# The start of an eight-core transformer kernel and the order of its calls rearranged

## The diff under test

The layer norm's inverse root (`inverse_root`) now comes ahead of all else in GpSimd's prologue, and only weight chunk 0 is split there. Chunks 1 to 3 are split by calls in the slots (`first_weights_high`, `first_weights_low`), and so are all rotary tables (`table`), of which one is made in each slot. The table input comes in four transfers, one for each tile, in place of one. ScalarE rounds the first input tile (`round_input(0)`) right after chunk 0. The loops of ScalarE, VectorE, GpSimd and TensorE have new orders and offsets, and the bank numbers are new; of `JOBS`, which follows TensorE's loop, the diff here shows nothing. The slots run from -7 and 10 further at the end, where `causal_add` is now called 12 slots behind. The arithmetic is the same.

```diff
@@ -53,8 +53,8 @@
 STEPS = DEPTH * NT
 CAUSAL = STEPS - 1
-DRAIN = 5
-SLOTS = range(-4, STEPS + DRAIN)
+DRAIN = 15
+SLOTS = range(-7, STEPS + DRAIN)
 WCH = 4
 LATE = NT - 1
@@ -78,52 +78,52 @@
 BANKS = 4
-BANK = {"Q": (0, 1,),
-        "K": (0, 1,),
-        "PT": (0, 1,),
-        "MIX": (1, 3, 2, 0,),
-        "GATE": (1,),
+BANK = {"Q": (2, 1,),
+        "K": (2, 1,),
+        "PT": (2, 0,),
+        "MIX": (3, 2, 0, 1,),
+        "GATE": (3,),
         "VALUE": (2,),
-        "OUT": (0,),
+        "OUT": (2,),
         "U": (0, 3,),
         "ROWS": (1,),
         "A_QKV": (3,),
-        "A_SCORES": (3,),
+        "A_SCORES": (1,),
         "A_PT": (3,),
-        "A_MIX": (3,),
+        "A_MIX": (0,),
         "A_OUT": (1,),
-        "MEAN": (2,),
-        "VAR": (2,),
-        "SPREAD": (0,),
-        "ATTN": (2,)}
+        "MEAN": (0,),
+        "VAR": (0,),
+        "SPREAD": (1,),
+        "ATTN": (0,)}
 JOBS = []
 for s in SLOTS:
...
@@ -215,7 +215,8 @@
         i_bank = [pj[0], pj[1], ring[0], ring[1]]
-        s_norm, s_tabs, s_masks, s_x, s_aw = (sem(n) for n in ("s_norm", "s_tabs", "s_masks", "s_x", "s_aw"))
+        s_norm, s_masks, s_x, s_aw = (sem(n) for n in ("s_norm", "s_masks", "s_x", "s_aw"))
+        s_tab = [sem(f"s_tab{t}") for t in range(NT)]
         s_wst = [sem(f"s_wst{n}") for n in range(2)]
         s_wvo = [sem(f"s_wvo{n}") for n in range(2)]
         s_wf = [sem(f"s_wf{n}") for n in range(2)]
@@ -376,7 +377,7 @@
                 layer = s // NT + 1
                 if (s + 1) // NT + 1 < DEPTH and c % 2 == 0:
                     load_split((s + 1) // NT + 1, (s + 1) % NT, c // 2)
-                if c == 1 and s % NT == 0 and layer + 1 < DEPTH:
+                if c == 3 and s % NT == NT - 1 and layer + 1 < DEPTH:
                     load_rotary(layer + 1)
                 if s < 2:
                     for k in range(3 * c, 3 * c + 3) if s == 0 else ():
@@ -390,27 +391,33 @@
                 if s == NT and c == 3:
                     sp.dma_start(aw_sb[:], aw).then_inc(s_aw, 16)
+            def load_table(t):
+                sp.dma_start(tab_sb[:, :, t], tabs[:, :, t]).then_inc(s_tab[t], 16)
+
             sp.dma_start(x_sb[:], x).then_inc(s_x, 16)
+            for half in range(2):
+                load_split(0, 0, half)
             sp.dma_start(eye[:], eyes).then_inc(s_norm, 16)
-            for c in range(2):
-                for half in range(2):
-                    load_split(0, c, half)
-            sp.dma_start(tab_sb[:], tabs).then_inc(s_tabs, 16)
+            for half in range(2):
+                load_split(0, 1, half)
             load_rotary(0)
+            load_table(0)
             for c in range(2, WCH):
                 for half in range(2):
                     load_split(0, c, half)
+                load_table(c - 1)
             sp.dma_start(mask_sb[:], masks).then_inc(s_masks, 16)
             sp.dma_start(eye_b[:], eyes_b).then_inc(s_masks, 16)
+            load_table(3)
             load_rotary(1)
             for half in range(2):
                 load_split(1, 0, half)
             for s in SLOTS:
-                load_pieces(s - 2, 1)
-                load_pieces(s - 2, 2)
-                load_pieces(s - 2, 3)
-                duplicate_rows(s - 3)
-                load_pieces(s - 1, 0)
+                load_pieces(s + 7, 0)
+                load_pieces(s + 7, 1)
+                duplicate_rows(s + 6)
+                load_pieces(s + 7, 2)
+                load_pieces(s + 7, 3)
             for t in range(NT):
                 sp.wait_ge(a_done, t + 1)
@@ -453,7 +460,7 @@
                 layer, t = n // NT, n % NT
                 if layer == 0:
-                    pool.wait_ge(s_tabs, 16)
+                    pool.wait_ge(s_tab[t], 16)
                 pool.wait_ge(s_qsc[layer % 2], 16 * (layer // 2 + 1))
                 if layer >= 2:
@@ -505,30 +512,36 @@
                 for layer, c in weight_chunks(s):
                     split_low(layer, c)
-            def next_rotary(s):
-                if s >= 0 and s + NT < STEPS:
-                    rotary(s + NT)
-
-            split_low(0, 0)
-            split_low(0, 1)
+            def table(n):
+                if not valid(n):
+                    return
+
+                rotary(n)
+
+            def first_weights_low(n, c):
+                if n:
+                    return
+
+                split_low(0, c)
+
             pool.wait_ge(s_power, 1)
             pool.wait_ge(i_rstd, 1)
             inverse_root(dev_r[:], dev_v[:]).then_inc(i_rstd, 1)
-            for t in range(NT):
-                rotary(t)
-            split_low(0, 2)
-            split_low(0, 3)
+            split_low(0, 0)
             for s in SLOTS:
-                turn(s + 3, 1)
-                next_weights_low(s + 3)
-                join(s + 3, 1)
-                normalise(s + 3)
-                probabilities(s + 2)
+                deviations(s + 1)
+                first_weights_low(s + 4, 2)
                 turn(s + 4, 0)
-                next_rotary(s + 3)
-                deviations(s + 1)
+                first_weights_low(s + 4, 3)
+                first_weights_low(s + 5, 1)
                 join(s + 4, 0)
+                turn(s + 4, 1)
+                join(s + 4, 1)
+                table(s + 5)
+                normalise(s + 4)
+                probabilities(s + 3)
+                next_weights_low(s + 4)
         @block.scalar
@@ -654,6 +667,12 @@
                 for layer, c in weight_chunks(s):
                     split_high(layer, c)
+            def first_weights_high(n, c):
+                if n:
+                    return
+
+                split_high(0, c)
+
             def round_input(n):
                 if n >= NT:
@@ -718,46 +737,48 @@
                     act.wait_ge(ring_filled, filled(("A_OUT", n - 2, 0)))
                 nc.scalar.activation(a_o[:, t % 2, :], bank_of(job)[:, 0:P], ACT.Copy).then_inc(a_o_ready, 1)
-            for c in range(WCH):
-                split_high(0, c)
+            split_high(0, 0)
+            round_input(0)
             act.wait_ge(s_norm, 16)
             nc.scalar.activation(eye_r[:], eye[:], ACT.Copy).then_inc(s_eye_r, 1)
             act.wait_ge(s_zero, 1)
             nc.scalar.activation(warm[:, 1:2], warm[:, 0:1], ACT.Exp)
-            round_input(0)
             for s in SLOTS:
+                gelu(s - 2, 0)
+                gelu(s - 2, 1)
+                gelu(s - 2, 2)
+                values_out(s - 1, 0)
+                rows_out(s)
+                values_out(s - 1, 1)
+                warm_exp(s - 1)
+                input_high(s + 2)
+                exponentials(s)
+                causal_exp(s + 2)
+                next_weights_high(s + 1)
+                causal_pT(s + 1)
+                queries(s + 1, 0)
+                square(s + 2, 0)
+                queries(s + 1, 1)
+                square(s + 2, 1)
+                copy_out(s + 2, 0)
+                first_weights_high(s + 2, 3)
+                keys(s + 1, 0)
+                centred_squares(s - 1)
+                keys(s + 1, 1)
+                square(s + 2, 2)
+                causal_qkv(s + 3)
+                first_weights_high(s + 3, 1)
+                causal_mixed(s)
+                probabilities_high(s, 0)
+                probabilities_high(s, 1)
+                square(s + 2, 3)
                 copy_out(s + 2, 1)
                 mixed_out(s, 0)
                 mixed_out(s, 1)
+                first_weights_high(s + 3, 2)
                 mixed_out(s, 2)
                 mixed_out(s, 3)
-                gelu(s - 1, 0)
-                causal_pT(s + 2)
-                gelu(s - 1, 1)
-                gelu(s - 1, 2)
-                values_out(s, 0)
-                warm_exp(s)
-                values_out(s, 1)
-                rows_out(s + 1)
-                input_high(s + 3)
-                exponentials(s + 1)
-                causal_qkv(s + 4)
-                queries(s + 2, 0)
-                queries(s + 2, 1)
-                square(s + 3, 0)
-                square(s + 3, 1)
-                copy_out(s + 3, 0)
-                keys(s + 2, 0)
-                keys(s + 2, 1)
-                square(s + 3, 2)
-                centred_squares(s)
-                causal_exp(s + 3)
-                probabilities_high(s + 1, 0)
-                probabilities_high(s + 1, 1)
-                causal_mixed(s + 2)
-                square(s + 3, 3)
-                next_weights_high(s + 3)
             nc.scalar.activation(warm[:, STEPS + 2:STEPS + 3], warm[:, 0:1], ACT.Silu)
@@ -1043,41 +1064,41 @@
             for s in SLOTS:
+                norms(s, 5)
+                norms(s, 6)
+                input_low(s + 1)
+                causal_bias(s + 1)
+                norms(s, 7)
+                norms(s, 8)
+                residual(s - 2)
+                sums(s - 1)
                 reciprocals(s - 1)
                 rope(s + 1, 0)
-                residual(s - 2)
```

(130 more changed lines are left out.)

## What the kernel has to compute

```python
xn = layernorm(x)
s = causal_attention(xn, qkv_w, out_w, out_b)        # one head of width 128, all 512 tokens
y = xn
for i in range(6):
    t = shift_tokens(y)                              # the upper 64 channels come from the token before
    q, k, v = split(t @ Wqkv[i])                     # 128 -> 3 * 1024
    q, k = l2norm(q) * q_scale[i], l2norm(k) * k_scale[i]
    q, k = rotary(q, +scale), rotary(k, 1 / scale)   # cos and sin tables by position
    a = softmax(mask(8 * q k^T)) v                   # own window and the one before
    y = a @ Wo[i] + y
    t = shift_tokens(y)
    h, g = split(layernorm(t) * ln_g[i] + ln_b[i]) @ W1[i] + b1[i]
    y = (h * gelu(g)) @ W2[i] + b2[i] + shifted input
return x + s * silu(y)
```

## Where the time went without the edit

| | |
|---|---|
| time, median of 3 runs | 495.37 us (494.18 to 496.91) |
| the profiled execution's own time | 493.12 us |
| its span on the slowest core; on all cores | 491.3 us; 484.4 to 491.3 us |
| TensorE (PE) busy | 445.1 us, 91% |
| VectorE (DVE) busy | 408.5 us, 83% |
| ScalarE (ACT) busy | 382.1 us, 78% |
| GpSimd (POOL) busy | 325.5 us, 66% |
| chain that ended last, by engine | PE 70%, DVE 17%, issue 4%, ACT 4%, DMA 2% |
| PE busy in 0 to 50 us, in 450 to 492 us | 24.2 us, 27.8 us |

### Profiler output for the unedited kernel

One profiled execution on the slowest core, in us unless ns is written; L12 is line 12 of the kernel. 1 busy time (PEld: TensorE's weight loads), 2 busy tenths in 40 slices (PEclk: granted clock), 3 DMA queues, 4 the chain that ended last, 5 costly groups with the idle time before them and its releaser, 6 DMA issues.

```text
span 491.3 us, 16669 instructions; the slowest of 8 cores (484.4 to 491.3 us)
## 1 busy us (share of the span) xinstructions
PE 445.1 (91%) x6454; PEld 371.3 (76%) x6454; DVE 408.5 (83%) x859; ACT 382.1 (78%) x728; POOL 325.5 (66%) x228
## 2 busy tenths in 40 slices
PE   3446999999999999999999999999999999999773
PEld 3234778888788888888878877888888888888663
DVE  2487799999999999999999999899999888875433
ACT  2334678889888889888988987988898798888544
POOL 4667876886886786687688678669767756750100
PEclk9997799999999999999999999999999999999986
DMA  7540212523131341132232123132112310110100
GB/s 136 141 127 13 62 39 76 125 62 82 43 85 51 94 110 40 31 104 61 73 100 60 33 77 109 29 87 58 49 59 72 80 35 17 45 29 22 40 1 21
DMA packets 35212, 31.74 MB, mean 65 GB/s; under 512 B 5952, under 2 KB 34624, under 8 KB 35136
## 3 DMA queue, kind: packets, MB, share of 16 engines
q1 hardware_dynamic: 35136, 30.69, 23.9%
HBM read 18.21 MB, written 0.26 MB: 38 GB/s over the span
## 4 chain that ended last, share of the span: by engine, by line
PE 70%; DVE 17%; issue 4%; ACT 4%; DMA 2%; POOL 1%; SPq 1%; DVEq 0%; ACTq 0%; POOLq 0%
PE ring L1095 28%; PE pj L1095 16%; PE sc L1095 11%; PE ring L1131 8%; DVE norm_v L826 7%; PE ring L1182 4%; DVE mx L862 3%; DVE norm_v L836 3%; DMA wst<-wqk_dram 2%; PE ring L1261 1%; PE ring L1192 1%; DVE ring L928 1%; DVE norm_p L783 1%; SPq L369 1%; ACT mixed L567 1%
## 5 line engine op out<-in xcount | busy, mean ns | idle before, releaser
L472 POOL TENSOR_TENSOR t<-t 128x1024 f32<-128x1024 f32 x48 | 113.8, 2371 | 48.1 <-DVE t L812 48.0
L553 ACT ACTIVATE sq<-pj 128x512 f32<-128x512 f32 x96 | 57.4, 598 | 34.1 <-PE pj L1095 32.0
L812 DVE TENSOR_TENSOR t<-pj,rot 128x512 f32<-128x512 f32 x96 | 66.1, 688 | 14.1 <-ACT sq L553 8.4
L491 POOL TENSOR_TENSOR t<-t,norm_r 128x1024 f32<-128x1024 f32 x24 | 45.7, 1905 | 46.0 <-DVE norm_r L792 40.9
L317 POOL TENSOR_TENSOR t<-raw,rot 128x512 f32<-128x512 f32 x48 | 61.6, 1284 | 7.0 <-ACT raw L562 7.0
L567 ACT ACTIVATE mixed<-ring 128x512 f32<-128x512 f32 x96 | 49.6, 603 | 18.1 <-PE ring L1095 18.1
L1095 PE MATMUL pj<-w_hi,xs_hi 128*128 128x512 f32 x96 | 46.7, 487 | 12.7 <-DVE xs_lo L966 11.7
L826 DVE TENSOR_REDUCE norm_v<-sq 128x32 f32<-128x2048 f32 x24 | 54.6, 2276 | 0.7 <-ACT sq L553 0.6
L1131 PE MATMUL ring<-eye,t 128*128 128x128 f32 x384 | 53.1, 284 | 1.9 <-POOL t L472 1.3
L1095 PE MATMUL ring<-mixed,wvo_sb 128*64 128x128 f32 x768 | 52.5, 279 | 1.6 <-ACT mixed L567 1.0
L501 POOL TENSOR_TENSOR pn<-e,den 128x1024 f32<-128x1024 f32 x24 | 45.7, 1906 | 11.9 <-DVE den L893 11.9
(11 more groups left out here) (124 smaller groups left out, 1057.8 us busy)
## 6 DMA issues: line engine op xcount, KB each, us to landing
x<-rows SPq DMA_DIRECT2D x144, 64.0 KB, 2.0
wst<-wqk_dram SPq DMA_DIRECT2D x48, 128.0 KB, 2.9
wvo_sb<-wvo_dram SPq DMA_DIRECT2D x48, 128.0 KB, 3.4
x<-rows SPq DMA_DIRECT2D x84, 32.0 KB, 1.8
wf_sb<-wf_dram SPq DMA_DIRECT2D x18, 134.5 KB, 3.2
wf_sb<-wf_dram SPq DMA_DIRECT2D x6, 134.0 KB, 3.2
qsc_sb<-qsc_dram SPq DMA_DIRECT2D x6, 128.0 KB, 5.4
tab_sb<-tabs_dram SPq DMA_DIRECT2D x1, 512.0 KB, 7.4
```

What stands on the lines that cost most here:

```text
L472: nc.gpsimd.tensor_tensor(v, v, t2[:, g, :], ALU.add).then_inc(joined.sem, 1)
L491: nc.gpsimd.tensor_tensor(v, v, norm_r[:, n % NORMS, H:2 * H].unsqueeze(2).to_broadcast([P, H, D]), ALU.mult).then_inc(normed.sem, 1)
L553: nc.scalar.activation(sq[:, c // 2, h:h + 512], pj[c % 2][:], ACT.Square).then_inc(squared.sem, 1)
L812: last = nc.vector.tensor_tensor(t1[:, n % 2, g, h:h + 512].rearrange("p (h d) -> p h d", h=heads), bank[:].rearrange("p (h d) -> p h d", ...
```

## Forecast, written ahead of the run

The prediction took TensorE to bound the long middle, with VectorE close behind. It summed 5 us from the start, 0 to 1 from the middle and 0 to 1 lost at the end: 495.4 - 5.4 = 490 us, range 482 to 500.

## On the chip

New time over old: 1.032, so slower.

The changed kernel takes 511.75 us against 494.77 us: 1.032 times as long, with a 95% interval of 1.022 to 1.041. It is slower by 17 us by the medians; one of its four runs (545.40 us) was in a slower state, with a lower clock on the cores of one die, and counts in the median but not in the ratio.

The account below looks back on a forecast made before the run.

Parts of the forecast that it names:

- 0 to 1 us gained: Long middle: TensorE, 49.60 of 50 us busy, bounds the kernel, so a new order there returns 0 to 1 us.
- likeliest case: Whole kernel: faster by over 0.5%, chance 0.60, with 490 us predicted.
- strongest other side: Middle: new VectorE order idles TensorE 0.5 us more in each of 24 slots, about 502 us; slower by over 0.5%: 0.26.
- 6 us earlier, 5 kept: Start: without two waits the first projection starts near 12 us, 6 us earlier; some 5 us reach the end.
- gave back 1 us for chunk 2: Start: about 1 us lost, as chunk 2's transfer comes later and its rounding stands ahead of ScalarE's first squares.
- 0 to 2 us lost: End, after the last layer's output: late `causal_add` delays the last three causal outputs; 0 to 2 us lost.
- a back-and-forth of VectorE and TensorE: End: late `causal_add` makes the last three causal outputs alternate between both engines after the last layer's output; 0 to 2 us.

## Review

### Why the prediction was wrong

It forecast 490 us, faster by about 5 us; the kernel became slower by 17 us, and 511.75 us lies outside its range of 482 to 500 us.

**The main cause.** The new order of the loops sets the steps 18.22 us apart in place of 17.43 us, and 22 distances make 14.0 us of the 18.4 us that core 6 lost (15.7 us of 18.4 us on the mean of the eight cores). The start is not in it: the old loops with the new start alone took 492.38 us, 1.001 times the kernel before (0.997 to 1.005), with 17.43 us between steps. Nor are the new offsets or most of the new banks the larger part: with the calls between the layer's output and the mix put back in relative order on TensorE, VectorE and ScalarE, offsets and all banks but one left new, the distance was 17.61 us, that is 0.61 of the 0.79 us were gone, and the time 499.09 us (ratio 1.016, 1.011 to 1.021). Of the 7.7 us left there against the kernel before, 4.0 are 22 times the 0.18 us still missing (an estimate).

**How the order costs it.** Each engine works its calls in order, and one chain runs through all of them in every step: last layer's output matmul, layer output, norms, residual, sums and rope on VectorE, third projection and probabilities' transposes on TensorE, copy on ScalarE, subtraction on VectorE, mix, and on to the next output matmul. In the kernel before, other matmuls fill the time in which this chain is on other engines. In the new order:

- The second transpose of the probabilities stands too close to the mix (2.13 us from start to start). With groups of scores and the fourth projection put between (2.83 us) the distance fell from 18.22 to 17.88 us and the time to 504.67 us.
- VectorE does the residual ahead of the sums and the rope, and the third projection waits for the rope. With two small operations (0.45 us) of the norms' inverse root left out besides, the distance fell to 17.61 us and the time to 497.97 us. The residual can't be put back alone: behind the first rope, with all else as in the changed kernel, it made the distance 19.16 us and the time 530.67 us, as TensorE's new order has the mean, which needs it, ahead of the third projection.
- ScalarE loads the exponentials' table behind the second copy of the values, after 0.95 us of standing idle, and splits weights between the exponentials and the queries. With both put back on the changed kernel the distance stayed at 18.22 us; with TensorE's and VectorE's stretch put back first, the same two moves took it from 18.00 to 17.61 us. This was a second chain just under the first.

**The middle, "0 to 1 us gained".** This is the step that failed. The prediction read 49.60 us busy of 50 as a floor that a new order can at most scrape, and gave its likeliest case no cost. The same number says that the old order hid nearly every wait for another engine, so that a new one had little to win and much to lose. What the runs showed in place of the gain is a cost of 0.79 us in each step, 14.0 us in all on core 6. The prediction did name a new order that makes TensorE idle as its strongest other side, with 502 us, which was the right kind of loss, but in the wrong place: it expected the shift of the scores to be held up by the squares' reduction, a rope and the maximum, of which only the rope is new ahead of the maximum. The shift isn't held up (on core 6 the maximum ends 0.65 us before TensorE reaches it); the third projection, the key transposes and the mix are.

**The start, "6 us earlier, 5 kept".** The mechanism was right in the main, and the term somewhat too large. On core 0 the first projection began 7.4 us earlier, at 10.78 us in place of 18.19 us. At the second step 3.9 us of the lead were left on the mean of the eight cores, from 1.9 us (core 3) to 5.9 us (core 0). The prediction gave back 1 us for chunk 2 and had no term for chunk 3, which the fourth projection needs. Its transfer can only be sent when chunk 1 has been split and its staging buffer is free: on core 3 ScalarE waited 4.37 us for it and rounded it at 19.81 us, on core 0 it came in time and was rounded at 15.40 us. The second step's input also waits, in VectorE's order, for the first step's chain of norms, in both kernels. The longer distances then used the lead up: by the ninth step the changed kernel was behind, on the same mean. In the old loops the same start was 1.8 us ahead at the second step and 0.8 us at the last, and the time showed no gain.

**The end, "0 to 2 us lost".** The size was about right: from the last layer's output matmul to the end it was 3.3 us more on core 6 (12.4 against 9.1 us), and half of that is the clock. That group of six matmuls took 0.94 us at a granted clock of 1.00 before and 1.62 us at 0.50, the lower of TensorE's two levels (1.2 and 2.4 GHz), in the changed kernel. Where it ran at 0.50 in the kernel before too (cores 0 and 3), the end took 10.8 and 10.6 us, and 10.8 us in the old loops with the new start, against 12.2 to 12.4 us in the changed kernel: some 1.6 us more at the same clock of that group. The one core of the changed kernel where the six took 0.97 us needed 11.9 us.

The mechanism named, a back-and-forth of VectorE and TensorE over the last causal outputs behind the last layer's output, is borne out by rows but not shown as the cause. In the changed kernel all four causal adds come behind that output, in the kernel before only two, and TensorE's last output matmul waits 0.54 us for an add. With the add called 2 slots behind in place of 12 the end still took 12.4 us, and the kernel 510.27 us; but all four adds then still come behind the output, so that this says nothing of the mechanism. TensorE's own calls have moved too: in the kernel before, one causal mix and two small output matmuls follow the layer's output matmul, and ScalarE begins the silu's table load 2.4 us after its start. In the changed kernel the last transposes and two rounds of mix, copy and output follow, and the load begins 5.7 us after it. Timeline of ScalarE on core 6, before and changed:

```profile
481.56 1.28 ACT L763 ACT_TABLE_LOAD   x1
```

```profile
500.04 1.28 ACT L784 ACT_TABLE_LOAD   x1
```

The output matmuls begin at 479.18 and 494.33 us. How the 1.6 us divide was not tried. The 3.7 us between the last step's input and that matmul fit the three to four slots between them at the longer distance (0.79 us each, an estimate), but were not tried either.

**The sum.** The terms of the prediction's sum (5 gained, 0 to 1 gained, 0 to 1 lost) make 5.0 us at their middles, not the 5.4 us that it took off, and its text has 0 to 2 us for the end. Neither changes the outcome.

**What stays open.** The last 0.18 us of each step. In the kernel with all three engines' stretch put back, TensorE still stands 0.19 us in each step before the key transposes, for GpSimd's `normalise`. The new order has both halves of the attention's output ahead of the projections, where the old one has one half behind them, ahead of the key transposes. To put that back was not tried, so it is argued only.

### What to carry to other kernels

In a software pipeline the distance of two steps is the number to read first, from any instruction that comes once in a step: it agreed over the eight cores to some hundredths of a microsecond and counts once for each step, while a better start counts once. An engine that is 99% busy isn't a guard against a new order; look, for each wait of it that the old order hides, at what stands between the producer's input and the consumer, and compare that with the time of the work that fills it. Calls on several engines form a set: putting back one of them can do nothing (ScalarE's alone) or harm (the residual's alone, 19 us), so undo the whole stretch before judging a call. And look in the trace whether an edit moved what it was meant to move: the causal add, called ten slots earlier, still came behind the same output.

### What the runs showed of the hardware

VectorE was busier in the faster kernel (408.5 us against 398.0 us on the slowest cores) with the same 859 instructions. A small operation on 128x32 elements takes 0.17 us, but beside GpSimd it can take as long as GpSimd's own. Timeline of the changed kernel, core 3:

```profile
27.12 2.34 POOL L479 TENSOR_TENSOR t<-t 128x1024 f32<-128x1024 f32 x1 [1.16 <-DVE t L833]
27.16 2.33 DVE L800 TENSOR_SCALAR norm_y<-norm_v 128x32 int32<-128x32 int32 x1
```

Both end at 29.5 us, while the same `norm_y` takes 0.17 us in the middle of the run (262.01 us on core 6), where GpSimd is idle. In the kernel before, another such operation is caught in nearly every step. Timeline of core 6, kernel before:

```profile
251.78 1.27 POOL L449 TENSOR_TENSOR w_lo<-wst,w_hi 128x512 fp32r<-128x512 f32 x1
252.15 0.93 DVE L836 TENSOR_SCALAR norm_v<-norm_v 128x32 f32<-128x32 f32 x1
```

Again both end together, at 253.1 us. This operation took 0.93 us in the median before and 0.17 us in the changed kernel, 19.6 against 4.1 us over its 24 steps on core 6, more than the whole difference of the two totals. Busy time of VectorE is therefore in part time in which it stands. The Trainium skill, page "SBUF — State Buffer", section "SBUF: two separate sides", says that VectorE and GpSimd share a port pair which, for VectorE's instructions in a two-port mode or with two SBUF inputs, one of the two engines holds for a whole instruction while the other blocks. The rows agree with the blocking; the mode of these operations is not in the trace.

The table load took 1.28 us wherever it stood, and what it costs depends on its place: moving it and the weights' split together gave nothing in the changed kernel, and 0.39 us a step once TensorE's and VectorE's stretch was as before. The Trainium skill, page "ScalarE: Activation LUTs", section "What ACT_TABLE_LOAD costs", gives about 1283 ns for the load, and a drain of about 1380 ns besides. The trace agrees on the load, with 1.28 us, but not on the drain: on core 6 the instruction before a load ends at 244.35 us, the load runs from 244.36 to 245.64 us, and the next instruction starts at 245.65 us.
